# A two-pass gated-attention kernel: Wq loaded behind the first batch's x, 22 attn slots, three turn banks

## What was changed

The load of Wq is issued behind the x tile with number 7, and the matmuls that form Wq^T Mk^T are run in steps 8 and 9, two column blocks a step. Pass two has 22 attn slots: 18 of its own and 4 in the third slot of `stage`, which pass two leaves free; all are filled before its loop. The turned softmax tiles of the last steps go round three PSUM banks in place of two, with a third `tinv`. The sum of `attn_acc` is taken a step later, `T` is spread before the first channel side and into another bank for batch 0, and POOL scales x of tile 1 before it adds the constant to tile 0.

```diff
-A2_SLOTS = 8
+A2_MAIN = 18
+A2_SLOTS = A2_MAIN + 4
...
-        attn2 = sb("attn2", [P, A2_SLOTS, 4 * K])
+        attn2 = sb("attn2", [P, A2_MAIN, 4 * K])
...
         def turn_bank(n):
-            late = n + LAG_TURN - NS - 2
-            return ps[:, 1, :] if late >= 0 and late % 2 == 0 else turn_b
+            k = n + LAG_TURN - NS - 2
+            return (ps[:, 1, :], ps[:, 2, :], turn_b)[k % 3] if k >= 0 else turn_b
...
+        def T_p(b):
+            return misc[:, CC:2 * CC] if b == 0 else aux_b[:, CC:2 * CC]
+        def attn2_slot(n):
+            q = n % A2_SLOTS
+            return attn2[:, q, :] if q < A2_MAIN else stage[:, 2, (q - A2_MAIN) * 4 * K:(q - A2_MAIN + 1) * 4 * K]
...
             for i in range(1, STAGE):
-                if i == 2:
-                    sp.dma_start(WqS, Wq.rearrange("(d p) c -> p d c", p=P)).then_inc(wq_loaded, 16)
                 sp.dma_start(stage[:, i, :], x_st[i]).then_inc(x_loaded[i], 16)
...
+                if n == SB - 1:
+                    sp.dma_start(WqS, Wq.rearrange("(d p) c -> p d c", p=P)).then_inc(wq_loaded, 16)
...
-            for i in range(HL_SLOTS, A2_SLOTS):
-                sp.dma_start(attn2[:, i, :], attn_dram[i]).then_inc(attn2_loaded[i], 16)
+            for i in range(HL_SLOTS, A2_MAIN):
+                sp.dma_start(attn2_slot(i), attn_dram[i]).then_inc(attn2_loaded[i], 16)
             sp.wait_ge(late_spilled, 16 * LATE_ATTN)
+            sp.wait_ge(gram_done, NS)
+            for i in range(A2_MAIN, A2_SLOTS):
+                sp.dma_start(attn2_slot(i), attn_dram[i]).then_inc(attn2_loaded[i], 16)
...
+            scale_x(1)
             add_constant(0)
-            for i in range(1, NS):
+            add_constant(1)
+            for i in range(2, NS):
                 scale_x(i)
                 add_constant(i)
...
-                if 5 <= s < 5 + CH:
-                    setup2(s - 5)
+                if SB <= s < SB + 2:
+                    setup2(2 * (s - SB))
+                    setup2(2 * (s - SB) + 1)
...
                     if s > NS + 1:
                         pe.wait_ge(xt_copied, 2 * NS)
-                        pe.wait_ge(*attn_done(n - 2))
+                        pe.wait_ge(*attn_done(n - 3))
...
             weights(0)
             token_weights()
+            spread_constant(0)
             channel_side(0)
-            spread_constant(0)
...
+                if s == NS - SB + LAG_PROBS:
+                    dve.tensor_tensor(gstd[:, :, :], var_e[:, :, :], rstd[:, :, :], ALU.mult).then_inc(bn_self, 1)
+                    dve.wait_ge(attn_added, NS - LATE_ATTN)
+                    dve.tensor_reduce(acc_sum[:, :], attn_acc[:, :].rearrange("p (t k) -> p k t", t=4), AX.X, ALU.add)\
+                       .then_inc(acc_summed, 1)
...
-                if s == NS + LAG_LOGITS - 1:
-                    ... (the same three instructions)
```

More of the change, by code:

```diff
@@ L106, in gated_attention_kernel @@
         tjunk = sb("tjunk", [P, 1])
-        tinv = sb("tinv", [P, 2, 4])
+        tinv = sb("tinv", [P, 3, 4])
         mcol = sb("mcol", [P, 1])
@@ L374, in _ @@
                         sp.wait_ge(attnT_ready, n - A2_SLOTS + 1)
-                        sp.dma_start(attn2[:, q, :], attn_dram[n]).then_inc(attn2_loaded[q], 16)
+                        sp.dma_start(attn2_slot(n), attn_dram[n]).then_inc(attn2_loaded[q], 16)
             for q in range(X_SLOTS):
@@ L623, in spread_scale @@
                     pe.wait_ge(rstd_ready, B)
-                    pe.wait_ge(xt_copied, 2 * NS)
+                    pe.wait_ge(*attn_done(NS - 1))
                 else:
@@ L635, in spread_constant @@
                     pe.wait_ge(bn_self, 8)
-                    pe.wait_ge(Wc_lo_ready, 1)
                 pe.wait_ge(r_bc_ready, b + 1)
                 for c in range(CM):
-                    mm = pe.transpose(aux_b[:, CC + c * P:CC + (c + 1) * P], Tcol[:, b, CM + c:CM + c + 1].to_broadcast([P, P]),
+                    mm = pe.transpose(T_p(b)[:, c * P:(c + 1) * P], Tcol[:, b, CM + c:CM + c + 1].to_broadcast([P, P]),
                                       ident[:, :])
@@ L647, in turn_attn @@
                 for t in range(4):
-                    mm = pe.transpose(turn2_b[:, t * P:(t + 1) * P], attn2[:, i % A2_SLOTS, t * K:(t + 1) * K], ident[:, :])
+                    mm = pe.transpose(turn2_b[:, t * P:(t + 1) * P], attn2_slot(i)[:, t * K:(t + 1) * K], ident[:, :])
                 mm.then_inc(attnT_ready, 1)
@@ L804, in _ @@
                         ins = act.activation(attn_late[:, late(n), t, 0:K], tb[:, t * K:(t + 1) * K], ACT.Identity,
-                                             scale=tinv[:, n % 2, t:t + 1])
+                                             scale=tinv[:, n % 3, t:t + 1])
                     ins.then_inc(attn_ready_act, 1)
@@ L838, in copy_constant @@
                     act.wait_ge(xr_ready, SB * (b - 1))
-                act.activation(T_bc[:, b % 2, :], aux_b[:, CC:2 * CC], ACT.Copy).then_inc(T_bc_ready, 1)
+                act.activation(T_bc[:, b % 2, :], T_p(b), ACT.Copy).then_inc(T_bc_ready, 1)
             def copy_attnT(i):
@@ L957, in _ @@
                     dve.wait_ge(tsum_e_ready, n + 1)
-                    if late(n) is not None and late(n) >= 2:
-                        dve.wait_ge(attn_ready_act, late(n) - 1)
-                    dve.reciprocal(tinv[:, n % 2, :], tsum_e[:, :]).then_inc(tinv_ready, 1)
+                    if late(n) is not None and late(n) >= 3:
+                        dve.wait_ge(attn_ready_act, late(n) - 2)
+                    dve.reciprocal(tinv[:, n % 3, :], tsum_e[:, :]).then_inc(tinv_ready, 1)
                     dve.wait_ge(tinv_ready, n + 1)
@@ L968, in _ @@
                         dve.tensor_tensor(attn[:, q, :].rearrange("p (t k) -> p t k", t=4), tb,
-                                          tinv[:, n % 2, :].unsqueeze(2).to_broadcast([P, 4, K]), ALU.mult).then_inc(attn_ready, 1)
+                                          tinv[:, n % 3, :].unsqueeze(2).to_broadcast([P, 4, K]), ALU.mult).then_inc(attn_ready, 1)
                 b = batch_at(s, 1)
```

## What the kernel has to compute

```python
def _L0_conv_ref(x, Wq, bq, Mk, Mv, bv, gamma, beta):
    b, h, w, c = x.shape
    idn = x
    q = jnp.einsum('bhwc,dc->bhwd', x, Wq) + bq
    qn = q.reshape(b, h * w, c)
    attn = jnp.einsum('bnc,kc->bnk', qn, Mk)
    attn = jax.nn.softmax(attn, axis=1)
    attn = attn / (EPS_L1 + attn.sum(axis=2, keepdims=True))
    out = jnp.einsum('bnk,ck->bnc', attn, Mv) + bv
    mean = out.mean(axis=(0, 1))
    var = out.var(axis=(0, 1))
    out = (out - mean) * jax.lax.rsqrt(var + EPS_BN) * gamma + beta
    out = out.reshape(b, h, w, c) + idn
    return jnp.where(out > 0, out, LEAK * out)

x = x + _L0_conv_ref(_gn(x), Wq, bq, Mk, Mv, bv, gamma, beta)   # _gn: group norm, 32 groups
```

## Where the time went without the edit

| | before |
|---|---|
| time, median of 3 runs | 1544.4 us (1543.96 to 1545.86) |
| profiled execution: time, span | 1544.07 us, 1542.3 us |
| PE, DVE, POOL, ACT busy | 96%, 81%, 76%, 61% |
| HBM read, written | 303.83 MB, 167.77 MB |
| DMA in 110 to 752 us (pass one) | 214 GB/s |
| DMA in 815 to 836 us (between the passes) | 111 GB/s |
| DMA in 836 to 860 us | 230 GB/s |
| DMA in 885 to 1500 us (pass two) | 422 to 423 GB/s |

### Its profile

The page is one execution under the profiler, slowest core; times in us unless marked ns, Lnnn a source line. Parts: engine busy times, 40 slices in busy tenths (PEclk is TensorE's granted clock), DMA queues, the critical chain, the costliest instruction groups (busy, mean ns, idle before and its releaser), DMA issues.

```text
span 1542.3 us, 26927 instructions
## 1 busy us (share of the span) xinstructions
PE 1476.1 (96%) x9491; PEld 1207.8 (78%) x9491; DVE 1243.3 (81%) x2276; ACT 948.3 (61%) x1611; POOL 1168.6 (76%) x780
## 2 busy tenths in 40 slices
PE   6999999999999999999998999999999999999997
PEld 6677777777777777777667999988888888888886
DVE  6778888888888888888766888888778877788776
ACT  4666665666666666666555666665555555555554
POOL 0257777777777777777765999988888888888886
PEclk9999999999999999999999999999999999999999
DMA  9656666666666656666575999999999999999997
GB/s 355 220 206 220 214 215 215 220 213 212 224 208 226 215 208 226 215 211 217 194 265 167 357 422 422 423 423 422 423 423 424 423 423 423 423 424 423 419 421 294
DMA packets 98276, 473.36 MB, mean 307 GB/s; under 512 B 10320, under 2 KB 16992, under 8 KB 48992
## 3 DMA queue, kind: packets, MB, share of 16 engines
q1 hardware_dynamic: 98144, 471.65, 79.3%
HBM read 303.83 MB, written 167.77 MB: 306 GB/s over the span
## 4 chain that ended last, share of the span: by engine, by line
PE 61%; SPq 18%; DMA 15%; DVE 3%; issue 1%; ACT 1%; POOL 1%; POOLq 0%; DVEq 0%; ACTq 0%
PE ps L555 21%; DMA attn<-attn_spill 15%; PE ps L524 14%; SPq L370 7%; PE ps L562 6%; SPq L365 5%; SPq L375 5%; PE ps L580 4%; PE ps L588 3%; PE ps L670 2%; PE ps L682 2%; PE ps L648 1%; PE ps L659 1%; PE ps L692 1%; PE ps L661 1%
## 5 line engine op out<-in xcount | busy, mean ns | idle before, releaser
L452 POOL TENSOR_TENSOR stage<-ring,r_bc 128x1024 f32<-128x1024 f32 x128 | 303.7, 2372 | 96.0 <-DVE ps L1097 80.8
L990 DVE BATCH_NORM_STATS2 bnst<-ring 128x6 f32<-128x512 f32 x512 | 316.0, 679 | 56.5 <-ACT ring L767 56.5
L555 PE MATMUL ps<-ring,ATs 128*128 128x512 f32 x768 | 354.0, 597 | 0.6 <-ACT soft L754 0.5
L460 POOL TENSOR_TENSOR stage<-stage,T_bc 128x1024 f32<-128x1024 f32 x128 | 307.7, 2404 | 15.2 <-ACT T_bc L839 4.2
L1103 DVE TENSOR_TENSOR ring<-ps,ring 128x1024 f32<-128x1024 f32 x256 | 301.5, 1219 | 3.2 <-ACT ps L860 1.4
L1097 DVE TENSOR_TENSOR ps<-ps,stage 128x512 f32<-128x512 f32 x256 | 177.3, 698 | 132.4 <-PE ps L661 113.3
L767 ACT ACTIVATE ring<-ps 128x1024 f32<-128x1024 f32 x256 | 248.1, 1021 | 54.8 <-PE ps L524 54.0
L524 PE MATMUL ps<-ident,stage 128*128 128x128 f32 x2048 | 246.5, 274 | 10.6 <-DMA stage<-in_x_dram 9.3
L854 ACT ACTIVATE stage<-ps,Tcol,rstd 128x512 f32<-128x512 f32 x256 | 188.3, 780 | 111.0 <-PE ps L694 110.9
L524 PEld LDWEIGHTS ps<-ident,stage 128*128 128x128 f32 x2048 | 228.3, 141 | 12.8 <-issue 5.7
L555 PEld LDWEIGHTS ps<-ring,ATs 128*128 128x128 f32 x768 | 136.0, 190 | 124.0 <-issue 122.4
(11 more groups left out here) (137 smaller groups left out, 2596.9 us busy)
## 6 DMA issues: line engine op xcount, KB each, us to landing
stage<-in_x_dram SPq DMA_DIRECT2D x128, 1024.0 KB, 5.1
ring<-in_x_dram SPq DMA_DIRECT2D x128, 1024.0 KB, 21.4
out_dram<-ring SPq DMA_DIRECT2D x128, 1024.0 KB, 21.4
attn<-attn_spill SPq DMA_DIRECT2D x128, 256.0 KB, 20.5
attn_spill<-attn SPq DMA_DIRECT2D x117, 256.0 KB, 2.2
attn_spill<-stage SPq DMA_DIRECT2D x11, 256.0 KB, 3.5
ring<-in_L_conv_Wq_dram SPq DMA_DIRECT2D x1, 1024.0 KB, 8.2
ring<-in_L_conv_Mk_dram SPq DMA_DIRECT2D x1, 256.0 KB, 5.0
```

What stands on the lines that cost most here:

```text
L452: pool.tensor_tensor(xr[:, i % 2, :, :], xt, r_bc[:, b % 2, :].unsqueeze(1).to_broadcast([P, 4, CC]), ALU.mult).then_inc(xr_scaled, 1)
L460: pool.tensor_tensor(xr[:, i % 2, :, :], xr[:, i % 2, :, :], T_bc[:, b % 2, :].unsqueeze(1).to_broadcast([P, 4, CC]), ALU.add).then_inc(xr ...
L555: pe.matmul(bank, ATs[:, par, c, :], ring[:, n % X_SLOTS, c * ST:(c + 1) * ST], start=(c == 0), stop=False, skip_group_check=True)
L990: ins = dve.bn_stats(bnst[:, s // SB % 2, c, s % SB, :], ring[:, s % X_SLOTS, c * ST:(c + 1) * ST])
```

## A guess before measuring

PE was taken to pace pass one, the DMA at 422 GB/s pass two from about 860 us; 1.3 + 3 + 2.5 + 10.5 = 17.3 us saved gave 1527.0 us, 8 in 10 between 1521.0 and 1534.0.

## On the chip

Run time went down by 0.62%.

The changed kernel takes 1535.6 us (median of 4 runs, 1533.97 to 1537.46), the kernel before 1544.8 us in the same comparison: a ratio of 0.9938, 95% interval 0.9923 to 0.9954, or 9.2 us less. The profiled execution took 1533.97 us, its span is 1532.3 us, 10.0 us shorter than before.

A forecast was written before the change was run, and what follows sets the result against it.

The forecast's parts named there:

- Setup, 1.3 us: Start of pass one: x tile 2 no longer lands behind Wq, so the first logits start some 1.3 us before 42.95.
- Turnover, 3 us: End of pass one: a third bank takes some 0.25 us from about nine steps, attn_acc's sum leaves the chain: 3 us.
- POOL scales tile 1 before it adds the constant to tile 0: Between the passes: POOL's chain loses one 2.4 us operation behind T, T comes about 2 us earlier; 2.5 us counted.
- Pass two, 10.5 us: Pass two: fourteen attn tiles loaded earlier, while the DMA is half idle, and a changed wait of PE; 10.5 us taken.
- the part by bytes: Pass two: 14 attn loads leave the saturated stretch, 8.7 us; by engines, last 14 tiles at about 5.1 not 5.68, 8 us.
- the part by readiness: Pass two: waiting for attn two tiles ahead becomes waiting for the next tile's x, worth most of a tile more.
- The rival of the prediction: Setup and pass two: late Wq holds first weights some 8 us, prefetched attn gains nothing; about 1548 us, no separate chance.

## Review

### Why the prediction was too low

The prediction was 1527.0 us, 17.3 us less than before; it came out 9.2 us less, at 1535.6 us. The main cause of the gain is what it was said to be in kind: 14 attn tiles of 256 KB are loaded between the passes, where the DMA moved 111 GB/s, and no longer in pass two, where it is full at 422 GB/s. With the old 8 slots and all the rest of the change the kernel took 1544.85 us beside 1545.55 us before; with the slots alone it took 1537.46 us; and with all of the change and 14 attn loads that nobody needs added to pass two it took 1545.39 us.

Of the 8.1 us that are missing, 6.1 were put ahead of pass two, where 6.8 us were forecast and 0.7 us showed in the times, and 2.0 on pass two, where 10.5 us were forecast and 8.5 us came. Step by step:

- **Setup, 1.3 us, by loading Wq behind the first batch's x: right.** The first logits start at 41.75 instead of 42.95 us.
- **Turnover, 3 us, by a third bank for the last turned tiles and a sum of attn taken a step later: right.** With three banks the last turns follow each other every 1.33 us, where a pair took 3.16 us; 3.97 us are won by the end of pass one, 2.8 of them behind the setup.
- **POOL scales tile 1 before it adds the constant to tile 0, and the constant T comes earlier, 2.5 us: wrong in sign.** Between the end of pass one and the first store the kernel lost 1.85 us. The step took POOL's chain for the one that sets the first store. In the kernel before it did: DVE's first product waited for POOL. In the changed kernel it waited for PE, and T, forecast 2 us earlier, came 11.2 us behind the end of pass one where it had come after 10.6 us. Two things happened. POOL's scaling of tile 1 now runs while DVE forms the batch norm's constants, and DVE's operation on 128x4 values was held from 821.85 to 824.15 us, until POOL was done. The Trainium skill, in "SBUF — State Buffer", under "SBUF: two separate sides", describes one port pair that GpSimd shares with a DVE operation that has two SBUF inputs, taken for a whole instruction by whichever starts first; the trace agrees with it, with POOL's start at 821.61 us, DVE's at 821.85 us, and 2.30 us against 0.15 for the operation. And TensorE's granted clock was at 1.2 GHz for 10.2 us, so that the matmuls of the first channel side took 0.63 instead of 0.40 us. With POOL's old order the first store left 1.29 us earlier, with PE's idle time filled by unused transposes 1.58 us, and with both 2.70 us, at 1531.73 us for the kernel, 0.9908 of the time before where the changed kernel has 0.9938.
- **Pass two, 10.5 us: the part by bytes right, the part by readiness wrong.** Fourteen tiles at 5.1 instead of 5.68 us were put at 8 us. On the share that lands last they went at 5.10 instead of 5.71 us, 14 x 0.61 = 8.5 us. To this the forecast added 2.5 us because PE would wait for the x of the next tile and no longer for the attn of two tiles ahead. PE does, and the engines finish 14.4 us earlier; but the kernel ends when the last store has landed, and the queue in front of it drains no faster: 9.3 us from issue to landing where it was 5.1. With the 14 loads put back into pass two and the attn tiles still ready early, the last store was issued 5.6 us earlier than before and the time was that of before, 1545.39 us.
- **How the gains add: the step that was left out.** The forecast summed what the engines win ahead of pass two, 6.8 us, at full price. Only the start of the stretch in which the DMA is full counts, and of that what reaches the DMA share that is last: the first store left 2.1 us earlier, x of tiles 12, 60 and 108 landed there 0.9, 1.6 and 1.4 us earlier, and all of the change but the slots is worth 0.7 us by the times, which is within their uncertainty (2.5 us less to 0.8 us more).

The rival of the prediction had two parts. A late Wq that would hold the first batch's weights by some 8 us had none of that effect: PE's first matmul on Wq started at 28.68 us, after a wait of 0.66 us for it. And the attn tiles that are loaded ahead did more than push back the x loads: alone they gave 8.1 us.

What stays open is why one of the 16 shares falls behind. The traces tell where it happens. Between 905 and 1440 us of the kernel before, the last landing fell back behind the 12th by 0.05 to 0.2 us at 80 of 95 stores, 8.2 us in sum, and stayed within 0.1 us at 183 of 192 loads of x and attn. Instruction fetches are not what makes this steady growth: the 77 packets of 16 KB in the kernel take about 0.94 us each, and one comes every 17 us in pass two, which is every third tile and not every store. No run shows what makes the stores slower on this share. The Trainium skill, in "DMA: Bandwidth & Descriptors", under "Why a DMA increments its semaphore by 16 and not by 1", says that the DMA engines finish independently and that only the full count of 16 means that all has landed; the landings here show it, with 5.5 us between the 15th and the 16th of the last store.

### What to carry to other kernels

Where the DMA is full until the end, count bytes: a change is worth what it takes out of the saturated stretch or how much sooner it starts that stretch, and an engine that finishes earlier only lengthens the queue in front of the last store. Before an operation of POOL is moved beside a chain of small operations on DVE, look at what DVE does at that moment, and before a chain between two phases is shortened, look at the granted clock there: both took back part of what the chain had won. To see whether engines or DMA end a kernel, take the landings of the last stores on the share that lands last. If they follow each other at the time of its packets, 2.4 to 2.6 us here for eight packets of 309 ns, the DMA ends it. The last store's own time from issue to landing is a weaker sign: it was 5.1 us in the kernel before, near the 4.5 us of the first store, and yet that kernel's last share had no pause.

### What the hardware showed that was not expected

- The 16 shares of a transfer do not stay together under a full queue: for x of tile 12 in the kernel before the last landed 0.1 us behind the 15th, for x of tile 127 it was 8.2 us in the kernel before and 7.6 us in the one after, with all 16 together at 422 to 423 GB/s all the time. The distance grows at the stores, by about 0.1 us each.
- A DVE operation on SBUF operands can be held until a POOL operation on SBUF ends: 128x4 values took 2.30 to 2.32 us in all four profiles with POOL's new order and 0.15 us in all four with the old one.
- The granted clock fell to 1.2 GHz between the passes for 0 to 10.2 us, depending on the kernel: 10.2 us in the changed kernel, 6.8 us in the same with 8 slots, 3.4 us in the kernel before, with the slots alone, with PE's idle time filled or with POOL's old order, none with both of the last two.
